# Attention and a two-expert mixture on one core: gate logits ahead of projections, choices counted by TensorE, slot arithmetic on VectorE, head loads ahead of output gathers, values written by ScalarE

## The chip, the core and the metric

The kernel runs on one core of a Trainium2 chip: TensorE (matrix products into PSUM), VectorE, ScalarE, GpSimd, SyncE (which here only issues transfers) and 16 DMA engines. The engines run their own instruction lists and meet at semaphores. The metric is device time in microseconds; three runs of the kernel before took 325.35, 326.69 and 327.25.

## The reference

The input is 4096 tokens of 128 channels. Attention here is across the 16 heads of one token, not across tokens; each token also goes through its two best of eight experts.

```python
x = L0_attn_x
xn = _layernorm(x, axis=-1)
x = x + _L0_attn_ref(xn, ...) + _L0_ffn_ref(xn, ...)
# attention: 16 heads of 8 channels, for each token
Q, K, V = ((xn @ W.T).reshape(b, s, 16, 8) for W in (Wq, Wk, Wv))
scores = jnp.einsum('bshd,bstd->bsht', Q, K) / math.sqrt(8)
out = jnp.einsum('bsht,bstd->bshd', softmax(scores), V).reshape(b, s, 128) @ Wfc.T
# experts: relu(xn @ W1 + b1) @ W2 + b2, eight of them, hidden width 512
gate_scores = softmax(xn @ Wg + bg)
topk_scores, topk_idx = jax.lax.top_k(gate_scores, 2)
top_probs = softmax(topk_scores)
out = sum of the two chosen experts' outputs, weighted by top_probs
```

## The kernel before

The order of all work is written out by hand, one list for each engine. Everything is fp32.

**Front.** Tokens come in four groups (`tile_statistics`, `mean_and_variance`, `normalised` on VectorE, L623 to L648); GpSimd raises the variance to the power -0.5 (`rstds`, L361). Between these steps GpSimd zeroes the buffers `qk` and `vb` by memset (L372 to L378). TensorE transposes the normalised tokens in eight chunks of 512 (`transpose_tokens`, L870), ScalarE copies them to `xnT`, and TensorE makes gate logits (`gate_logits`, L876) and query, key and value projections (`project`, L887) from them. Projections of chunks 0 to 3 stand among the transposes (L942 to L964), the others in the attention loop.

**Routing.** VectorE adds the gate bias and finds the best and the second-best expert of each token (L675, `largest`, `second_largest`, to L695). GpSimd makes running sums of the choices over a partition's 32 tokens (`running_choices`, L410), TensorE adds the other partitions' counts (`count_choices`, L933, in the attention loop), ScalarE copies the counts out (L583), GpSimd turns them into tiles of 256 or 128 rows for each expert and a slot for each choice (`expert_tiles`, `token_slots`, L428 to L471), and VectorE casts the slots to integers (`slot`, L727). Then GpSimd scatters the rows of tokens to their slots in DRAM, 64 indirect transfers of 128 rows (`route`, L399). `routed` counts them.

**Attention.** A chunk's projections are copied from PSUM to `stage` by ScalarE (`stage_head`), written to DRAM (`write_head`) and read back in another layout: queries and keys by eight transfers of SyncE (`load_queries_and_keys`, L283), values by eight of ScalarE (`load_values`, L543). TensorE makes scores in two halves (`pair_scores`, L902), VectorE takes maxima and differences (L749, L755), ScalarE exponentials (L549), VectorE transposes them (L762), TensorE weighs the values (`weigh_values`, L920), VectorE divides (`normalise`, L768 and L771). SyncE writes the result to DRAM (`write_outputs`, L287), gathers it in a third layout (`gather_outputs`, L294), and TensorE projects it (`project_heads`, L930). SyncE's queue is one list: a transfer that must wait for a semaphore holds all behind it. `staged`, `written`, `scores`, `on_ready`, `on_out`, `fc_mm` are these semaphores.

**Experts.** SyncE loads four sets of weights (L327), writes and gathers outputs of chunk 6, waits for `routed`, loads the first slots (L321) and the table of all rows' weights (`stage<-slots`, L338). 40 tiles follow on TensorE (L1003, L1013, L1022) with ScalarE and VectorE behind it; GpSimd scatters the weighted rows back (L506), and a tail adds them to the tokens.

## Time and profile before

| | us |
|---|---|
| median of the runs | 326.69 |
| the profiled execution's own time | 324.71 |
| its span, from first to last instruction | 322.9 |
| TensorE busy | 250.1 (77%) |
| VectorE busy | 170.1 (53%) |
| GpSimd busy | 174.6 (54%) |
| ScalarE busy | 75.9 (23%) |
| chain that ended last: TensorE, GpSimd, issue, DMA | 40%, 20%, 7%, 5% |

The span is 40 slices of 8.07 us. The front lies in the first six, attention from about 41 to 147 us, the experts from 158 us, the tail from 297 us. In the rows below, PE is TensorE, PEld its weight loads, DVE VectorE, ACT ScalarE, POOL GpSimd, SPq and ACTq the transfers that SyncE and ScalarE issue. Names such as `wb`, `stage`, `dif` or `xg` are buffers that serve several stages one after the other: `wb` holds gate logits and choices before it holds expert weights.

### The profile page before, as it was taken

How to read it: one execution, taken by the hardware profiler on the slowest of the kernel's cores; microseconds unless marked ns; L12 is line 12 of the kernel's file. 1: busy time of each engine (PE TensorE's matmuls, PEld its weight loads, DVE VectorE, ACT ScalarE, POOL GpSimd, SP SyncE). 2: the span in 40 equal slices, each digit the busy share in tenths (PEclk: the TensorE clock that was granted, in tenths of full speed). 3: DMA queues.
4: the chain of work that ended last, by engine and by line, in shares of the span. 5: the costliest groups of instructions: out<-in, count | busy, mean ns of one | idle time of the engine just before them, and what ended most of it. 6: DMA issues, size and time to landing. Idle time of an engine off the chain costs nothing.

```text
span 322.9 us, 8189 instructions
## 1 busy us (share of the span) xinstructions
PE 250.1 (77%) x3221; PEld 211.5 (65%) x3221; DVE 170.1 (53%) x418; ACT 75.9 (23%) x173; POOL 174.6 (54%) x202
## 2 busy tenths in 40 slices
PE   0089968997966869871389999999999999999000
PEld 0056844774744757761279999999999999999000
DVE  2999385364444486542074445455454445454084
ACT  1025512222211010100022424233332333332000
POOL 7788525367777777777005363554634537345300
PEclk9999997999999589997589999999999999999755
DMA  6985649786987767676977687978879878781298
GB/s 188 413 320 113 141 109 167 159 165 181 200 205 186 197 178 182 194 241 243 97 108 230 208 275 227 276 235 233 276 220 278 227 248 272 217 263 35 83 410 319
DMA packets 90198, 68.76 MB, mean 213 GB/s; under 512 B 65216, under 2 KB 74944, under 8 KB 90160
## 3 DMA queue, kind: packets, MB, share of 16 engines
q1 hardware_dynamic: 82928, 56.72, 64.1%
q0 software_dynamic: 4320, 9.15, 8.0%
q10 hardware_dynamic: 2912, 2.37, 3.1%
q8 instruction: 26, 0.43, 0.5%
q14 instruction: 12, 0.10, 0.1%
...
## 4 chain that ended last, share of the span: by engine, by line
PE 40%; POOL 20%; issue 7%; DMA 5%; DVE 5%; POOLq 0%; SPq 0%
POOL slots L399 19%; PE ps L1013 19%; PE ps L1022 19%; DMA stage<-slots 3%; PE ps L1003 2%; DVE xt L860 2%; DVE xt L858 2%; DMA vb<-ybuf 1%; DMA slots<-xrow,slot 1%; DMA ybuf<-ex,dst_of 1%; POOL ybuf L506 1%; POOLq L58 0%; PE ps L930 0%; SPq L321 0%; DVE xrow L814 0%
## 5 line engine op out<-in xcount | busy, mean ns | idle before, releaser
L506 POOL DMA_INDIRECT ybuf<-ex,dst_of x71 | 68.0, 957 | 81.0 <-DVE ex L842 66.9
L399 POOL DMA_INDIRECT slots<-xrow,slot x64 | 61.8, 966 | 21.1 <-issue 21.1
L1013 PE MATMUL ps<-dif,wb 128*128 128x256 f32 (+1 forms) x320 | 70.8, 365 | 1.4 <-DVE xrow L814 0.8
L1022 PE MATMUL ps<-wb,xrow 128*128 128x128 f32 x568 | 69.8, 275 | 0.0
L1022 PEld LDWEIGHTS ps<-wb,xrow 128*128 128x128 f32 x568 | 66.6, 192 | 0.7
L1013 PEld LDWEIGHTS ps<-dif,wb 128*128 128x128 f32 x320 | 54.5, 194 | 8.1 <-issue 1.9
L814 DVE TENSOR_SCALAR xrow<-ps,wb 128x256 f32<-128x256 f32 (+1 forms) x80 | 32.6, 449 | 41.9 <-PE ps L1013 41.9
L602 ACT ACTIVATE xrow<-ps,wb 128x256 f32<-128x256 f32 (+1 forms) x80 | 31.6, 446 | 83.2 <-PE ps L1013 83.2
L902 PE MATMUL ps<-qk 64*32 64x128 f32 x1024 | 31.7, 395 | 10.1 <-DMA qk<-qkv 10.1
L920 PE MATMUL ps<-vb,etz 128*32 128x72 f32 x1024 | 33.8, 302 | 2.7 <-DVE etz L762 2.2
L920 PEld LDWEIGHTS ps<-vb,etz 128*32 128x32 f32 x1024 | 31.2, 128 | 7.1 <-DVE etz L762 3.7
L902 PEld LDWEIGHTS ps<-qk 64*32 64x32 f32 x1024 | 22.9, 136 | 19.0 <-DMA qk<-qkv 11.8
L838 DVE TENSOR_TENSOR ex<-ps,wb 128x256 f32<-128x256 f32 (+1 forms) x40 | 15.8, 394 | 36.9 <-PE ps L1022 36.9
L887 PE MATMUL ps<-xnT,wqkv 128*128 128x512 f32 x48 | 27.4, 683 | 4.2 <-ACT stage L526 4.2
L549 ACT ACTIVATE ex<-dif 128x512 f32<-128x512 f32 x16 | 10.1, 633 | 65.1 <-DVE dif L755 44.7
L1003 PE MATMUL ps<-ident,xg 128*128 128x128 f32 x71 | 14.8, 281 | 11.0 <-DMA xg<-slots 11.0
L595 ACT COPY dif<-ps 128x256 f32<-128x256 f32 (+1 forms) x40 | 13.9, 348 | 25.4 <-PE ps L1003 23.9
L1003 PEld LDWEIGHTS ps<-ident,xg 128*128 128x128 f32 x71 | 9.9, 146 | 13.7 <-issue 11.3
L647 DVE TENSOR_SCALAR xrow<-xt,mean,rstd 128x128 f32<-128x128 f32 x32 | 18.5, 947 | 0.7 <-POOL rstd L364 0.4
L749 DVE TENSOR_REDUCE mx<-ps 128x32 f32<-128x512 f32 x16 | 10.9, 679 | 14.6 <-PE ps L902 14.6
L870 PE MATMUL ps<-ident,xrow 128*128 128x128 f32 x32 | 5.9, 314 | 16.4 <-DVE xrow L647 16.4
L842 DVE TENSOR_SCALAR ex<-ex,slot_of 128x128 f32<-128x128 f32 x71 | 17.6, 286 | 1.4
...
## 6 DMA issues: line engine op xcount, KB each, us to landing
...
xg<-slots SPq DMA_DIRECT2D x31, 128.0 KB, 4.1
...
```

Source lines behind the costliest of these rows:

```text
L399: pool.indirect_dma_start(out=slots, out_offset=bass.IndirectOffsetOnAxis(ap=slot[:, k, t:t + 1], axis=0), in_=xrow[:, t, :], in_offset=No ...
L506: pool.indirect_dma_start(out=ybuf, out_offset=bass.IndirectOffsetOnAxis(ap=dst_of[:, at + n:at + n + 1], axis=0), in_=ys[:, u % RING, n, ...
L602: nc.scalar.activation(hT[:, r, j, 0:n], p_h[j][:, 0:n], ACT.Relu, bias=wb[:, r, b1_at + j:b1_at + j + 1]).then_inc(h_act, 1)
L647: last = v.tensor_scalar(xrow[:, t, 0:DM], xt[:, t, :], mean[:, t:t + 1], rstd[:, t:t + 1], ALU.subtract, ALU.mult)
L814: v.tensor_scalar(hT[:, r, j, 0:n], p_h[j][:, 0:n], wb[:, r, b1_at + j:b1_at + j + 1], 0.0, ALU.add, ALU.max).then_inc(h_vec, 1)
L842: last = v.tensor_scalar(ys[:, r, n, :], ys[:, r, n, :], slot_of[:, 2, at + n:at + n + 1], None, ALU.mult)
L887: mm(to, wqkv[:, k, :], xnT[:, m * CH:(m + 1) * CH], start=True, stop=True).then_inc(proj_mm, 1)
L902: last = mm(p_s[32 * c:32 * c + 32, 2 * h + a, at:at + NJ * H], qk[rows, b, 1 - pg:3 - pg, :, g].rearrange("p a h -> p (a h)"), qk[rows, b ...
L920: last = mm(p_o[32 * r:32 * r + 32, e, s * REGIONS * VW:(s + 1) * REGIONS * VW], etz[:, b, s // 2, blk, pg:pg + 2, :].rearrange("p k i -> ...
L1003: last = nc.tensor.transpose(p_x[:, n * P:(n + 1) * P], xg[:, r, n, 0:DM], ident[:])
L1013: mm(p_h[j][:, 0:n], wb[:, r, w1_at + j * P:w1_at + (j + 1) * P], xgT[:, r, 0:n], start=True, stop=True).then_inc(h_mm, 1)
L1022: last = mm(p_y[u % 2][:, n * DM:(n + 1) * DM], hT[:, r, j, n * P:(n + 1) * P], wb[:, r, w2_at + j * DM:w2_at + (j + 1) * DM], start=(j == ...
```

## The change

- TensorE makes all gate logits behind the first chunk's projections; projections of chunks 1 to 3 follow.
- GpSimd's running sums go. TensorE adds the choices of all partitions for each (token, expert) column (`sum_choices`), ScalarE spreads the two sums over 128 columns, and three products with constant tables (`carry`, `upper`) give each choice's rank and the totals (`count_choices`). GpSimd makes the tables in the front, where five `iota` constants (not shown) now stand too; its weights (`signed_weights`) no longer run step by step.
- Tiles and slots are computed on VectorE, from PSUM, ahead of attention's first maxima; before, these steps stood on GpSimd and between attention's steps on VectorE.
- GpSimd's memsets of `qk` and `vb`: one of `qk`'s halves is zeroed by ScalarE, one of `vb`'s by VectorE at the very start, the rest by GpSimd, mostly behind the last normalisation.
- SyncE loads a chunk's queries and keys ahead of the gather of outputs, in two halves with the write of outputs between them; head writes follow.
- Values are written to DRAM by ScalarE (`write_values`) from chunk 1 on.

TensorE's front list is shown in its order further below. The diff, cut to its core:

```diff
             def write_heads_of(m):
-                for k in range(3):
+                for k in range(3 if m == 0 else 2):
...
             write_heads_of(0)
-            sp.wait_ge(qk_zero, 2)
+            sp.wait_ge(qk_zero[0], 1)
             load_queries_and_keys(0)
             write_heads_of(1)
+            write_heads_of(2)
+            sp.wait_ge(qk_zero[1], 3)
             load_queries_and_keys(1)
-            write_heads_of(2)
             write_heads_of(3)
-            load_queries_and_keys(2)
-            write_heads_of(AHEAD)
             for m in range(NC - 1):
-                later = m + AHEAD + 1
+                if m + 2 < NC:
+                    load_queries_and_keys(m + 2, range(0, NJ // 2))
                 if m > 0:
                     write_outputs(m - 1)
-                if later < NC:
-                    write_head(later, 0)
-                    write_head(later, 1)
+                if m + 2 < NC:
+                    load_queries_and_keys(m + 2, range(NJ // 2, NJ))
+                if m + AHEAD < NC:
+                    write_heads_of(m + AHEAD)
                 if m > 0:
                     gather_outputs(m - 1)
-                if m + 3 < NC:
-                    load_queries_and_keys(m + 3)
-                if later < NC:
-                    write_head(later, 2)
...
             g.memset(zeros, 0.0).then_inc(fill_ready, 1)
-            g.memset(qk[:, 0], 0.0).then_inc(qk_zero, 1)
+            g.memset(qk[:, 1, 3:3 + NJ // 2], 0.0).then_inc(qk_zero[1], 1)
             rstds(0)
-            g.memset(qk[:, 1], 0.0).then_inc(qk_zero, 1)
+            g.iota(rank[:], [[-1, E]], base=E, channel_multiplier=0, **exact).then_inc(const, 1)
+            g.memset(ones[:], 1.0).then_inc(const0, 1)
+            pool.wait_ge(const0, 3)
+            g.affine_select(out=upper[:], in_=ones[:], compare_op=ALU.is_gt, fill=0.0, base=0,
+                            pattern=[[1, P]], channel_multiplier=-1).then_inc(carry_ready, 1)
+            g.affine_select(out=lower, in_=ones[:, 0:E * E].rearrange("p (a b) -> p a b", b=E), compare_op=ALU.is_gt, fill=0.0, base=0,
+                            pattern=[[1, E], [-1, E]], channel_multiplier=0).then_inc(lower_ready, 1)
+            pool.wait_ge(mod_ready, 1)
+            for k in range(2):
+                g.affine_select(out=carry[:, k], in_=mod_e[:].unsqueeze(1).to_broadcast([P, NT + 1, E]), compare_op=ALU.is_gt, fill=0.0,
+                                base=-k * P, pattern=[[E, NT + 1], [1, E]], channel_multiplier=-1).then_inc(carry_ready, 1)
             rstds(1)
-            g.memset(vb[:, 0], 0.0).then_inc(vb_zero, 1)
...
             rstds(2)
-            g.memset(vb[:, 1], 0.0).then_inc(vb_zero, 1)
             rstds(3)
+            pool.wait_ge(xn_ready, NC)
+            g.memset(vb[:, 1], 0.0).then_inc(vb_zero[1], 1)
+            g.memset(qk[:, 1, 0:3], 0.0).then_inc(qk_zero[1], 1)
+            g.memset(qk[:, 1, 3 + NJ // 2:], 0.0).then_inc(qk_zero[1], 1)
             g.memset(etz[:, :, :, :, 1, :].rearrange("p a b n k -> p (a b n) k"), 0.0).then_inc(etz_zero, 1)
...
-            def running_choices():
...
+            def write_values(m):
+                slot_ = m % STAGES
+                act.wait_ge(staged, 3 * m + 3)
+                act.dma_start(qkv[m, 2].rearrange("(b p x) -> p b x", b=REGIONS, p=P),
+                              stage[:, slot_, 2, :].rearrange("p (b x) -> p b x", b=REGIONS)).then_inc(written[slot_], 16)
...
+            act.wait_ge(fill_ready, 1)
+            stack = qk[:, 0].rearrange("p k h g -> p (k h g)")
+            for at in range(0, stack.shape[1], 1024):
+                n = min(1024, stack.shape[1] - at)
+                last = nc.scalar.copy(stack[:, at:at + n], zeros[:, 0:n])
+            last.then_inc(qk_zero[0], 1)
             transposed_tokens(0)
             transposed_tokens(1)
             stage_heads(0)
-            transposed_tokens(2)
-            stage_heads(1)
-            transposed_tokens(3)
-            stage_heads(2)
-            transposed_tokens(4)
-            transposed_tokens(5)
-            stage_heads(3)
-            transposed_tokens(6)
-            transposed_tokens(7)
-            act.wait_ge(vb_zero, 2)
-            load_values(0)
+            for c in range(2, NC):
+                transposed_tokens(c)
+            stage_head(1, 0)
             act.wait_ge(gexp_in, 1)
             nc.scalar.activation(c2, g1, ACT.Exp).then_inc(gexp, 1)
+            stage_head(1, 1)
+            stage_head(1, 2)
             act.wait_ge(gexp_in, 2)
             nc.scalar.activation(gm[:, 5, :], gm[:, 2, :], ACT.Exp).then_inc(gexp, 1)
+            write_values(1)
+            stage_head(2, 0)
+            stage_head(2, 1)
+            act.wait_ge(sum_mm, 1)
+            nc.scalar.copy(spread, p_sums.unsqueeze(2).to_broadcast([P, 2, P])).then_inc(sums_spread, 1)
+            act.wait_ge(gexp_in, 3)
+            nc.scalar.activation(gm[:, 4, :], gm[:, 3, :], ACT.Exp).then_inc(gexp, 1)
+            stage_head(2, 2)
+            write_values(2)
+            act.wait_ge(vb_zero[0], 1)
+            load_values(0, range(0, 4))
+            stage_heads(3)
+            write_values(3)
+            load_values(0, range(4, REGIONS))
             exps(0, 0)
             stage_heads(AHEAD)
             exps(0, 1)
-            act.wait_ge(gexp_in, 3)
-            nc.scalar.activation(gm[:, 4, :], gm[:, 3, :], ACT.Exp).then_inc(gexp, 1)
+            write_values(AHEAD)
+            act.wait_ge(vb_zero[1], 1)
...
+                    write_values(later)
...
+            v.memset(vb[:, 0], 0.0).then_inc(vb_zero[0], 1)
+            dve.wait_ge(ident_ready, 1)
+            v.tensor_reduce(mod_e[:], ident[:].rearrange("p (t e) -> p e t", e=E), AX.X, ALU.add).then_inc(mod_ready, 1)
...
-                v.tensor_tensor(g3, over_t(rank[:]), over_e(a), ALU.is_equal).then_inc(choices_ready, 1)
+                step(v.tensor_tensor(g3, over_t(rank[:]), over_e(a), ALU.is_equal))
+                v.tensor_tensor(choices, g2, g3, ALU.add).then_inc(choices_ready, 1)
...
+            def expert_tiles():
+                magic = 8388608.0
+                pairs_of, singles_of = tiles_of[:, 0, :], tiles_of[:, 1, :]
+                dve.wait_ge(count_mm, 1)
+                v.tensor_scalar(pairs_of, totals, 0.5, 1.0 / ST, ALU.subtract, ALU.mult).then_inc(dv, 1)
...
+                step(v.tensor_scalar(singles_of, totals, (P - 1) / 2.0, 1.0 / P, ALU.add, ALU.mult))
+                step(v.tensor_scalar(tiles_of[:], tiles_of[:], magic, None, ALU.add))
+                step(v.tensor_scalar(tiles_of[:], tiles_of[:], magic, None, ALU.subtract))
+                step(v.scalar_tensor_tensor(singles_of, pairs_of, -float(SH), singles_of, ALU.mult, ALU.add))
+                dve.wait_ge(lower_ready, 1)
+                step(v.tensor_tensor(terms, tiles_of[:].unsqueeze(2).to_broadcast([P, 2, E, E]),
+                                     lower.unsqueeze(1).to_broadcast([P, 2, E, E]), ALU.mult))
+                step(v.tensor_reduce(before[:], terms, AX.X, ALU.add))
+                step(v.tensor_tensor(ends[:], before[:], tiles_of[:], ALU.add))
+                step(v.scalar_tensor_tensor(to_single[:], ends[:, 0, :], float(SH), before[:, 1, :], ALU.mult, ALU.add))
+                v.tensor_scalar(to_single[:], to_single[:], -float(P), float((BLOCKS - 1) * P), ALU.mult, ALU.add).then_inc(dv, 1)
...
+            def token_slots():
+                choices_before = earlier.rearrange("p (t e) -> p t e", e=E)
+                v.scalar_tensor_tensor(lg, over_t(tiles_of[:, 0, :]), float(ST), choices_before, ALU.mult, ALU.is_le).then_inc(dv, 1)
...
+                step(v.scalar_tensor_tensor(choices, over_t(before[:, 0, :]), float(ST), choices_before, ALU.mult, ALU.add))
+                step(v.tensor_tensor(lg, lg, over_t(to_single[:]), ALU.mult))
+                step(v.tensor_tensor(choices, choices, lg, ALU.add))
                 dve.wait_ge(rows_ready, 1)
-                dve.wait_ge(counts_copied, 1)
-                dve.wait_ge(paired_ready, 1)
-                v.tensor_tensor(lg, earlier.rearrange("p (t e) -> p t e", e=E), over_t(paired[:]), ALU.is_ge).then_inc(unpaired_ready, 1)
-            def token_slots():
-                dve.wait_ge(slot_sums, 2)
-                v.tensor_reduce(gm[:, 2, :], g2, AX.X, ALU.add).then_inc(dv, 1)
...
-                step(v.tensor_reduce(gm[:, 3, :], g3, AX.X, ALU.add))
+                both = gate[:, 2:4]
+                step(v.tensor_tensor(both, both, choices.unsqueeze(1).to_broadcast([P, 2, NT, E]), ALU.mult))
+                step(v.tensor_reduce(gm[:, 2:4, :], both, AX.X, ALU.add))
                 v.tensor_copy(slot[:], gm[:, 2:4, :]).then_inc(slot_ready, 1)
...
             largest()
             second_largest()
+            top_difference()
+            token_weights()
+            expert_tiles()
+            token_slots()
             dve.wait_ge(etz_zero, 1)
             for k in range(NC):
                 maxima(k, 0)
                 differences(k, 0)
-                if k == 0:
-                    top_difference()
                 transposed(k, 0)
-                if k == 2:
-                    token_slots()
                 if k > 0:
                     normalise(k - 1)
                 maxima(k, 1)
                 differences(k, 1)
-                if k == 0:
-                    token_weights()
                 if k > 2:
                     add_attention(k - 3)
                 transposed(k, 1)
-                if k == 1:
-                    behind_pairs()
...
+            def sum_choices():
+                pe.wait_ge(choices_ready, 1)
+                pe.wait_ge(const0, 3)
+                pairs_te = choices.rearrange("p t e -> p (t e)")
+                for k in range(2):
+                    last = mm(p_sums[:, k:k + 1], pairs_te[:, k * P:(k + 1) * P], ones[:, 0:1], start=True, stop=True)
+                last.then_inc(sum_mm, 1)
             def count_choices():
-                pe.wait_ge(m_ready, 1)
-                pe.wait_ge(const, 2)
-                so_far = runs[:, 1]
-                mm(p_earlier, upper[:], choices.rearrange("p t e -> p (t e)"), start=True, stop=False)
-                mm(p_earlier, ones[:], so_far[:, pad - 1:pad - 1 + NT, :].rearrange("p t e -> p (t e)"), start=False, stop=True)
-                mm(p_totals, ones[:], so_far[:, pad + NT - 1, :], start=True, stop=True).then_inc(count_mm, 1)
+                pe.wait_ge(carry_ready, 3)
+                pe.wait_ge(sums_spread, 1)
+                mm(p_counts, spread[:, 0], carry[:, 0].rearrange("p t e -> p (t e)"), start=True, stop=False)
+                mm(p_counts[:, 0:NT * E], upper[:], choices.rearrange("p t e -> p (t e)"), start=False, stop=False)
+                mm(p_counts, spread[:, 1], carry[:, 1].rearrange("p t e -> p (t e)"), start=False, stop=True).then_inc(count_mm, 1)
...
                 weigh_values(m)
-                if m == 0:
-                    count_choices()
```

TensorE's list in the front, before, from the gate logits of chunk 1 on (L870 transposes, L876 gate logits, L887 projections):

```order
L876 MATMUL ps<-wgs,xnT 128x8 [waits xnT_ready]
L876 MATMUL ps<-wgs,xnT 128x8 x3
L887 MATMUL ps<-xnT,wqkv 128x512
L887 MATMUL ps<-xnT,wqkv 128x512 [waits staged] x2
L870 MATMUL ps<-ident,xrow 128x128 [waits xnT_ready,xn_ready]
L870 MATMUL ps<-ident,xrow 128x128 x3
L876 MATMUL ps<-wgs,xnT 128x8 [waits xnT_ready]
L876 MATMUL ps<-wgs,xnT 128x8 x3
L887 MATMUL ps<-xnT,wqkv 128x512 [waits staged] x3
L870 MATMUL ps<-ident,xrow 128x128 [waits xnT_ready,xn_ready]
L870 MATMUL ps<-ident,xrow 128x128 x3
L876 MATMUL ps<-wgs,xnT 128x8 [waits xnT_ready]
```

The same engine now, from the transposes of chunk 7 on (L843 transposes, L849 gate logits, L860 projections, L912 the column sums, L919 the first counting product):

```order
L843 MATMUL ps<-ident,xrow 128x128 [waits xnT_ready,xn_ready]
L843 MATMUL ps<-ident,xrow 128x128 x3
L849 MATMUL ps<-wgs,xnT 128x8 [waits xnT_ready]
L849 MATMUL ps<-wgs,xnT 128x8 x3
L849 MATMUL ps<-wgs,xnT 128x8 [waits xnT_ready]
L849 MATMUL ps<-wgs,xnT 128x8 x3
L860 MATMUL ps<-xnT,wqkv 128x512
L860 MATMUL ps<-xnT,wqkv 128x512 [waits staged] x4
L912 MATMUL ps<-ones,wb 128x1 [waits const0,choices_ready]
L912 MATMUL ps<-ones,wb 128x1
L860 MATMUL ps<-xnT,wqkv 128x512 [waits staged]
L919 MATMUL ps<-wb 128x264 [waits sums_spread,carry_ready]
```

Projections of chunks 1 to 3 have moved behind the last gate logits, and the two new steps of counting stand between those of chunk 2.

SyncE's list in attention before, from the write of chunk 0's outputs on:

```order
L287 DMA o_heads<-on 128x512 [waits on_ready]
L267 DMA qkv<-stage 128x16x32 [waits staged] x2
L294 DMA oT<-o_heads 128x4x64 [waits on_out0]
L294 DMA oT<-o_heads 128x4x64
L283 DMA qk<-qkv 16x2x512 [waits written1,scores]
L283 DMA qk<-qkv 16x2x512 x7
L270 DMA qkv<-stage 128x8x64 [waits staged]
L287 DMA o_heads<-on 128x512 [waits on_ready]
```

SyncE's list now, from the head loads of chunk 3 on (L286 loads, L290 write of outputs, L270 head writes, L297 gather):

```order
L286 DMA qk<-qkv 16x2x512 [waits written0,scores]
L286 DMA qk<-qkv 16x2x512 x3
L290 DMA o_heads<-on 128x512 [waits on_ready]
L286 DMA qk<-qkv 16x2x512 [waits written0,scores]
L286 DMA qk<-qkv 16x2x512 x3
L270 DMA qkv<-stage 128x16x32 [waits staged] x2
L297 DMA oT<-o_heads 128x4x64 [waits on_out0]
L297 DMA oT<-o_heads 128x4x64
L286 DMA qk<-qkv 16x2x512 [waits written1,scores]
```

The eight head loads have moved ahead of the gather, and the write of outputs lies between their halves.

VectorE's list around attention's first maxima (L749), before:

```order
L695 TENSOR_TENSOR wb<-rank,gm 128x256 [waits dv]
L749 TENSOR_REDUCE mx<-ps 128x32 [waits scores,etz_zero]
L755 TENSOR_TENSOR dif<-ps,mx 128x512 [waits mx_ready]
L701 TENSOR_REDUCE gm<-wb 128x32 [waits choices_ready,gexp]
L702 RECIPROCAL gm<-gm 128x32 [waits dv]
L703 TENSOR_SCALAR gm<-gm 128x32 [waits dv]
L704 TENSOR_TENSOR gm<-gm 128x32 [waits dv]
L762 STREAM_TRANSPOSE etz<-ex 128x16x2x16 [waits ex_ready]
L749 TENSOR_REDUCE mx<-ps 128x32 [waits scores]
L755 TENSOR_TENSOR dif<-ps,mx 128x512 [waits mx_ready]
```

And now, where the first maxima are L726:

```order
L689 TENSOR_SCALAR to_single<-to_single 128x8 [waits dv]
L695 SCALAR_TENSOR_TENSOR wb<-tiles_of,ps 128x256
L697 SCALAR_TENSOR_TENSOR wb<-before,ps 128x256
L698 TENSOR_TENSOR wb<-wb,to_single 128x256 [waits dv]
L699 TENSOR_TENSOR wb<-wb 128x256 [waits dv]
L702 TENSOR_TENSOR wb<-wb 128x512 [waits rows_ready,dv]
L703 TENSOR_REDUCE gm<-wb 128x64 [waits dv]
L704 CAST slot<-gm 128x64 [waits dv]
L726 TENSOR_REDUCE mx<-ps 128x32 [waits scores,etz_zero]
L732 TENSOR_TENSOR dif<-ps,mx 128x512 [waits mx_ready]
```

The whole slot arithmetic, to the cast, has moved ahead of the first maxima.

## Rows read from the trace of the kernel before

**Rows 1.** Chain that ended last, in order of time (start, us, what)

```profile
72.78 1.25 POOL slots L399
...
152.87 2.59 DMA slots<-xrow,slot
...
156.39 8.11 DMA stage<-slots
```

**Rows 2.** Windows: PE, PEld, DVE, ACT, POOL busy, granted clock, DMA share, GB/s

```profile
80.00:95.00 15.00, 12.10 (x286) 8.67 (x278) 6.50 (x10) 2.92 (x5) 11.34 (x13) 1.00 0.91 208
200.00:296.00 96.00, 96.00 (x687) 89.65 (x686) 47.25 (x138) 32.59 (x86) 48.12 (x51) 1.00 0.78 236
```

**Rows 3.** Timeline of routing: start, us, engine, line, op, shapes, [idle before]

```profile
46.39 0.68 DVE L749 TENSOR_REDUCE mx<-ps 128x32 f32<-128x512 f32 x1
...
59.88 0.70 PE L938 MATMUL ps<-wb,upper 128*128 128x256 f32 x2
...
71.72 0.20 DVE L727 CAST slot<-gm 128x64 uint32<-128x64 f32 x1
```

**Rows 4.** Timeline at the end of attention

```profile
126.83 1.19 DVE L771 TENSOR_TENSOR on<-ps,rec 128x256 f32<-128x256 f32 x2
...
157.88 0.66 PE L1003 MATMUL ps<-ident,xg 128*128 128x128 f32 x2 [10.96 <-DMA xg<-slots]
```

**Rows 5.** Timeline of SyncE's queue at the end of attention

```profile
133.53 0.51 SPq L287 DMA_DIRECT2D o_heads<-on  x1
136.58 1.85 SPq L294 DMA_DIRECT2D oT<-o_heads  x2
139.51 3.74 SPq L327 DMA_DIRECT2D wb<-in_wpack  x4
143.30 0.65 SPq L287 DMA_DIRECT2D o_heads<-on  x1
151.47 0.93 SPq L294 DMA_DIRECT2D oT<-o_heads  x2
```

**Rows 6.** Costliest groups on the page: count, busy, mean ns, idle before

```profile
L647 DVE TENSOR_SCALAR xrow<-xt,mean,rstd 128x128 f32<-128x128 f32 x32 | 18.5, 947 | 0.7 <-POOL rstd L364 0.4
```

**Rows 7.** Timeline of the front

```profile
5.60 1.65 DVE L626 BATCH_NORM_STATS2 dif<-xt 128x6 f32<-128x128 f32 x8 [5.60 <-DMA xt<-in_x]
...
9.87 4.79 POOL L374 MEMSET qk<- 128x5632 f32 x1
9.95 5.36 DVE L647 TENSOR_SCALAR xrow<-xt,mean,rstd 128x128 f32<-128x128 f32 x4
...
16.31 1.10 DVE L647 TENSOR_SCALAR xrow<-xt,mean,rstd 128x128 f32<-128x128 f32 x4
...
18.38 1.71 PE L876 MATMUL ps<-wgs,xnT 128*128 128x8 f32 x8
...
19.95 4.50 PE L887 MATMUL ps<-xnT,wqkv 128*128 128x512 f32 x6
...
24.29 0.60 PE L870 MATMUL ps<-ident,xrow 128*128 128x128 f32 x4
...
24.72 0.96 PE L876 MATMUL ps<-wgs,xnT 128*128 128x8 f32 x8
...
41.02 0.42 DVE L675 TENSOR_TENSOR wb<-ps,bgs 128x256 f32<-128x256 f32 x1 [5.84 <-PE ps L876]
```

**Rows 8.** Timeline of one chunk's exponential and SyncE's transfers

```profile
76.92 0.63 ACT L549 ACTIVATE ex<-dif 128x512 f32<-128x512 f32 x1 [2.85 <-DVE dif L755]
...
77.92 3.67 SPq L267 DMA_DIRECT2D qkv<-stage  x2
...
85.15 5.72 SPq L283 DMA_DIRECT2D qk<-qkv  x8
```

**Rows 9.** Waits of the whole run: us in total, times, longest us

```profile
PE ps L902 <- DMA qk<-qkv: 10.1, 5, 2.9
...
PE ps L930 <- DMA oT<-o_heads: 2.7, 1, 2.7
```

162 lines of the change are left out of this document (48 added, 114 removed).

## The prediction

> **What bounds the kernel now.** I read the chain that ended last first. It runs through GpSimd from 72.78 us, the first of 64 scatters of token rows into slots, to the last at 152.87, whose rows land 2.59 later, at 155.47 [rows 1]. That instant, from here on T, releases the slot loads and the table of row weights (stage, 8.11 us). Behind that table TensorE is busy without a gap (96.00 of the 96 us from 200 on [rows 2]), so every microsecond taken from T is taken from the run, and what ends later than T gains nothing. The scatters follow each other by (152.87 - 72.78) / 63 = 1.27 us, and their start hangs on one event: the cast that writes `slot` at 71.72 [rows 3].
>
> Next I asked what is late second, since a much earlier T only uncovers it. TensorE had finished attention at 157.88 - 10.96 = 146.9 and then waited for a slot load [rows 4]. SyncE had its own tail: o_heads(5) at 133.53, its gather at 136.58, the first four expert weights from 139.51, o_heads(6) at 143.30, its gather only at 151.47 [rows 5]. The loads of slots stand behind that gather in the queue, so with T free of scatters it would still be about 152.4. Routing alone is thus worth only 3 us. The rest must come from attention and SyncE's queue.
>
> **The front.** VectorE's 32 normalisations take 18.5 us together [rows 6], though four of them undisturbed take 1.10 [rows 7]: 32 x 0.275 = 8.8. The excess of 9.7 falls where a GpSimd memset runs: four take 5.36 beside one of 4.79 [rows 7]. The change puts most of these memsets behind the last normalisation, one on ScalarE, and one on VectorE ahead of the inputs. VectorE's memset has no row; GpSimd writes 5632 elements in 4.79, so 4608 would be 3.9. VectorE waits for x until 5.60 anyway [rows 7]; I take 0, bounds 0 and 2 (half GpSimd's rate: 7.8 - 5.6). ScalarE's zeroing is 5632 elements, eleven times a 512-element exponential of 0.63 [rows 8] or 6.9 at most, in a stretch where ScalarE has no other work before the first transposes near 12: 0, or 1 if it begins a little late. GpSimd's tables stand between two rstd steps; if they hold VectorE like a memset, some 2 us, still hidden, as follows.
>
> Normalisation would thus end near 26. TensorE is then late: its first projection, at 19.95 before, moves up by the 4.3 that the first four normalisations lose, less 0.6 for the pace of transposes, so to 16.3, and takes 4.50 to 20.8. Behind it come 6 transpose groups of 0.60 and 7 gate groups of 0.96 [rows 7], 10.3 us, since the other projections now follow: gates done at 31.1, against 41.02 when VectorE took them up before. VectorE's choice of two experts took 46.39 - 41.02 = 5.37 for 12 instructions [rows 3, 7]; with one more, 5.8: choices at 37.0.
>
> The table of choices is then counted: a column sum, a spread by ScalarE and two hops, 1.0 together; three matrix products of about 0.65 (0.70 for the one that exists [rows 3]), 1.9; so 39.9. VectorE's slot arithmetic: ten small instructions of about 0.23 (0.20 and a step; the cast of rows 3), 2.3; four of 256 elements at 0.45 (5.37 / 12), 1.8; two of 512 at 0.68 [rows 3] and the cast, 1.7. `slot` stands at 45.7, against 71.92. First scatter 0.86 later, as before, at 46.6; last lands at 46.6 + 80.1 + 2.6 = 129.3. Routing stops being the bound by more than 10 us. GpSimd's own chain of prefix sums and small steps goes; its weights (3 instructions) stand beside VectorE's arithmetic.
>
> One unknown: GpSimd's late memsets, 4608 + 3584 + 1024 elements, take 7.8 us at the rate above, from 26 to 33.8, and VectorE's choosing starts beside them at 31.1. If they hold it as they hold a normalisation, that costs up to 2.7; if not, 0. No row shows an instruction with two inputs beside a memset; the nearest is the normalisation's hold. I take 0, since choosing has hardly an instruction of the normalisation's kind, and keep 2.7. The Trainium skill, SBUF — State Buffer, "Who interferes with whom", says that a VectorE instruction with two SBUF inputs is held only by a GpSimd instruction that reads SBUF, so a memset would cost nothing here.
>
> **Attention's start.** Before, the first maximum is at 46.39 with half the routing behind it. Now all of it stands ahead, to 45.7, and TensorE's scores wait until ScalarE has staged chunk 3: after the count at 39.9 TensorE projects it, while ScalarE issues one value write and four value loads (about 0.6 each) and then copies three times 0.6, to 44.7; the first scores are two microseconds more, 46.7. The front's gain is spent exactly here: attention starts as before, 0, bounds -3 and +2.7. Other new waits are met early: SyncE's for zeroed keys (33 at the latest, its loads are due at 38), ScalarE's for zeroed values (30, due at 55), TensorE's for `slot` before its first output projection (46, due near 90).
>
> **Attention's pace.** SyncE is the queue that is late: in one chunk two head writes take 3.67 and eight head loads 5.72 of issue alone [rows 8], with a gather between them, and it stands waiting between o_heads and its gather. TensorE waits 10.1 us in five places for head loads and 2.7 once for a gather [rows 9]. Loads ahead of gathers, with o_heads written between their halves, should remove these: 12.8. Against it: ScalarE now waits for its own copy before it issues the value write (an exponential and a copy, 1.2), in chunks 5, 6 and 7 on the loop from exponential to staging to projection: 3.6. And the DMA engines are busy 0.91 of the stretch 80 to 95 [rows 2]: 13.65 of 15 us is transfer time, so of the longest wait, 2.9 [rows 9], which lies there, about 1.4 can go and 1.5 stay; with some of the chunk before, 2. Net 12.8 - 3.6 - 2 = 7.2. Bounds: 0 (the transfers take what the order gives) and 12.8.
>
> The page DMA: Bandwidth & Descriptors of the Trainium skill, "Issuing engines are not separate DMA queues", speaks against this part: all issuers feed the same 16 engines and another issuer saves only issue time. That is the first rival below.
>
> **The sum.** Normalisation of chunk 5 ends at 126.83 + 1.19 = 128.0 [rows 4]; o_heads(5) went out 5.5 later because SyncE was behind. With 7.2 off, 120.8, and SyncE on time: write to gather 3.05 and gather to weights 2.93 [rows 5] give weights at 126.9; four take 3.74; o_heads(6) at 130.7, its landing and gather 151.47 - 143.30 = 8.2 later, 138.9, 0.93 more: T at 139.8, where TensorE ends attention too (146.9 - 7.2 = 139.7). T moves by 155.5 - 139.8 = 15.7; I take 15 for small losses. The profiled run took 324.71 (its span 322.9 and 1.8 around it), 2.0 under the median 326.69: 309.7 there, 311.7 for the median.
>
> **Rivals.**
> 1. DMA engines set the pace, attention stays at its own speed. For: 0.91 above. Against: the late part of attention has gaps and the waits have an order as their cause. SyncE is still on time, so T is 7.2 later than in the sum, 147.0: gain 8.5, 318.2.
> 2. TensorE sets the pace: all 12.8 come back and the value writes hide. For: ScalarE has long idle stretches. T at 139.8 - 5.6 = 134.2, still behind the scatters' 129.3: gain 21, 305.7.
> 3. TensorE stays at its lower level through the front: its first gate group, at 18.38 after an idle start, took 1.71 against 0.96 later [rows 7], which is 1.2 against 2.4 GHz; it has two idle stretches near 34 and 42 now. Then 10.3 becomes 18.5, counts 1.9 more, projections 2 to 3: 13 later, T near 153: gain 2.5, 324.2.
> 4. Slower: ScalarE's queue becomes the bound. Each value write holds all behind it (value loads, exponentials, staging). If its issue takes 3.67 (the two head writes of rows 8), with 1.2 of waiting and eight loads behind it each 0.3 slower, a chunk loses 7.3; over chunks 4 to 7, 29. Taking off the 12.8, T is 16 past rival 1's 147.0, 163: 7.7 slower, 334. It decides from (12.8 + 8.5) / 4 = 5.3 per chunk.
>
> **Chances.** Forecast 0.46, rival 1 0.20, rival 2 0.19, rival 3 0.09, rival 4 0.06. The range 303.5 to 321 takes in the first three with 2 to 3 us on either side for the start's bounds; 3 and 4 are left out. Half a per cent, 1.6 us, is what can be told from no change here: faster 0.90, same 0.04, slower 0.06.
>
> **What would show it.** Normalisations near 0.28 throughout; gate logits taken up near 31; `slot` near 46; the last scatter landing near 130 with the slot loads released by SyncE's gather and not by it; first maximum near 46.5; few waits for head loads; weights near 127; the stage load near 141. The forecast is wrong if the first maximum comes after 51, if waits for head loads stay near 10 us, or if ScalarE's copies start late behind a value write.

## The result and the profile after

The changed kernel took 311.79 us in the median of four runs (309.55 to 314.31), the kernel before beside it 326.50. The ratio is 0.953, 95% interval 0.944 to 0.962. The runs fall into two pairs, 309.55 and 310.0, 313.58 and 314.31; the profile is of the slowest, which the ratio leaves out (as it does any run over 1.5% above the fastest of its kernel), and its instants are set against a forecast of 309.7 for a profiled execution. A second set of six runs gave 314.86 (313.10 to 316.93) and a ratio of 0.965 (0.961 to 0.968). The same code thus moved by 1.2% from set to set. Below, times are compared within a set, and where a comparison crosses sets the text says so.

| | before | after |
|---|---|---|
| profiled execution, its span | 324.71, 322.9 | 314.31, 312.6 |
| cast of `slot` starts | 71.72 | 45.84 |
| last scatter issued | 152.87 | 126.86 |
| first maximum of attention | 46.39 | 47.84 |
| first slot load issued (T) | 155.47 | 144.47 |
| third tile's hidden layer starts | 168.81 | 158.21 |

The span lost 10.3 us, T 11.0, the start of the third tile 10.6: the gain is T's move. The chain that ended last no longer runs through GpSimd (20% before, 1% now). This line is from the page of the changed kernel:

```profile
PE 59%; DMA 13%; DVE 9%; SPq 6%; ACTq 5%; issue 4%; ACT 2%; POOL 1%; POOLq 0%; DVEq 0%
```

VectorE's timeline after, the rows that answer [rows 3, 6, 7] (start, us, engine, line, op):

```profile
1.83 3.90 DVE L604 MEMSET vb<- 128x4608 f32 x1 [1.83 <-issue]
...
10.14 1.51 DVE L601 TENSOR_SCALAR xrow<-xt,mean,rstd 128x128 f32<-128x128 f32 x4
...
12.96 1.10 DVE L601 TENSOR_SCALAR xrow<-xt,mean,rstd 128x128 f32<-128x128 f32 x4
...
23.82 2.14 DVE L601 TENSOR_SCALAR xrow<-xt,mean,rstd 128x128 f32<-128x128 f32 x8 [0.43 <-POOL rstd L364]
30.72 0.42 DVE L632 TENSOR_TENSOR wb<-ps,bgs 128x256 f32<-128x256 f32 x1 [4.75 <-PE ps L849]
...
31.64 0.43 DVE L636 TENSOR_TENSOR wb<-wb,gm 128x256 f32<-128x256 f32 x1
...
34.84 0.71 DVE L650 TENSOR_TENSOR wb<-wb,rank 128x256 f32<-128x256 f32 x1
...
45.84 0.20 DVE L704 CAST slot<-gm 128x64 uint32<-128x64 f32 x1
47.84 0.69 DVE L726 TENSOR_REDUCE mx<-ps 128x32 f32<-128x512 f32 x1 [1.80 <-PE ps L875]
```

The first four normalisations stand beside GpSimd's small tables and take 1.51, all others at most 1.10 for four; the 5.36 of [rows 7] is gone. GpSimd's late memsets lie beside VectorE's choosing, in GpSimd's timeline:

```profile
26.03 3.94 POOL L394 MEMSET vb<- 128x4608 f32 x1 [2.24 <-DVE xrow L601]
...
31.22 1.81 POOL L396 MEMSET qk<- 128x2048 f32 x1
...
34.58 1.45 POOL L411 COPY vb<-own 128x512 f32<-128x512 f32 x2
...
46.99 1.23 POOL L417 DMA_INDIRECT slots<-xrow,slot  x1 [5.50 <-DVE slot L704]
```

SyncE's queue at the end of attention, which answers [rows 5]:

```profile
127.60 0.33 SPq L290 DMA_DIRECT2D o_heads<-on  x1
129.94 1.55 SPq L297 DMA_DIRECT2D oT<-o_heads  x2
132.58 4.72 SPq L327 DMA_DIRECT2D wb<-in_wpack  x4
137.35 0.43 SPq L290 DMA_DIRECT2D o_heads<-on  x1
143.48 0.94 SPq L297 DMA_DIRECT2D oT<-o_heads  x2
144.47 1.02 SPq L321 DMA_DIRECT2D xg<-slots  x2
145.53 0.47 SPq L338 DMA_DIRECT2D stage<-slots  x1
```

The slot loads now follow the gather of chunk 6 by 0.05 us, 17.6 us after the last scatter was issued: SyncE's turn releases them. The gather in turn comes 6.1 us behind the o_heads write, whose landing it waits for.

Two sets of waits (total, times, longest), of TensorE from 46 to 150 us and of ScalarE from 46 to 100, stand against [rows 9]:

```profile
PE ps L860 <- ACT stage L461: 6.4, 5, 3.5
...
PE ps L875 <- DMA qk<-qkv: 1.5, 1, 1.5
```

```profile
ACT ex L490 <- DMA qkv<-stage: 7.6, 2, 4.3
...
ACT stage L461 <- DMA qkv<-stage: 5.2, 2, 3.3
```

TensorE's waits for head loads went from 10.1 to 1.5. In their place ScalarE's exponentials and staging copies come late, and TensorE waits 6.4 for its copies (4.2 before). The view puts ScalarE's idle time down to head writes (before, 2.2 us for its copies and none for its exponentials), but its timeline shows something else: from its value write to the exponential, ScalarE issues four value loads. From 50 to 104 us four of them took 3.0 us on average, against 2.5 in values_by_sync (below), where SyncE writes the values.

```profile
68.14 0.39 ACTq L474 DMA_DIRECT2D qkv<-stage  x1
68.63 3.68 ACTq L484 DMA_DIRECT2D vb<-qkv  x4
72.41 0.64 ACT L490 ACTIVATE ex<-dif 128x512 f32<-128x512 f32 x1 [4.30 <-DMA qkv<-stage]
```

### The profile page after: what moved, and what is told of

Read it like the earlier page. It is cut to its first block, busy times and chain, and to the rows that moved or that the text cites. A ratio compares the mean times of both kernels' runs of the same rounds, so it can differ in the third digit from the quotient of the medians.

```text
span 312.6 us, 8198 instructions
## 1 busy us (share of the span) xinstructions
PE 253.1 (81%) x3225; PEld 212.4 (68%) x3225; DVE 170.5 (55%) x434; ACT 81.4 (26%) x179; POOL 154.3 (49%) x171
## 4 chain that ended last, share of the span: by engine, by line
PE 59%; DMA 13%; DVE 9%; SPq 6%; ACTq 5%; issue 4%; ACT 2%; POOL 1%; POOLq 0%; DVEq 0%
PE ps L989 19%; PE ps L998 19%; PE ps L875 5%; PE ps L860 5%; PE ps L893 4%; ACTq L484 4%; DMA vb<-ybuf 3%; DMA o_heads<-on 3%; DMA stage<-slots 3%; PE ps L849 2%; PE ps L979 2%; DMA qkv<-stage 2%; SPq L286 2%; DMA vb<-qkv 1%; ACT stage L461 1%
## 5 line engine op out<-in xcount | busy, mean ns | idle before, releaser
L875 PE MATMUL ps<-qk 64*32 64x128 f32 x1024 | 32.7, 394 | 4.5 <-ACT stage L464 3.1
L860 PE MATMUL ps<-xnT,wqkv 128*128 128x512 f32 x48 | 29.2, 724 | 6.4 <-ACT stage L461 6.4
L490 ACT ACTIVATE ex<-dif 128x512 f32<-128x512 f32 x16 | 10.1, 633 | 61.0 <-DVE dif L732 33.1
L860 PEld LDWEIGHTS ps<-xnT,wqkv 128*128 128x128 f32 x48 | 9.1, 217 | 16.6 <-ACT stage L461 8.9
L726 DVE TENSOR_REDUCE mx<-ps 128x32 f32<-128x512 f32 x16 | 10.9, 683 | 17.0 <-PE ps L875 13.3
L739 DVE STREAM_TRANSPOSE etz<-ex 128x512 f32<-128x512 f32 x16 | 11.4, 711 | 14.2 <-ACT ex L490 7.6
L815 DVE TENSOR_SCALAR ex<-ex,slot_of 128x128 f32<-128x128 f32 x71 | 17.6, 286 | 1.4
L843 PE MATMUL ps<-ident,xrow 128*128 128x128 f32 x32 | 6.0, 318 | 13.0 <-DVE xrow L601 13.0
L461 ACT COPY stage<-ps 128x512 f32<-128x512 f32 x16 | 9.2, 587 | 25.5 <-PE ps L860 12.3
## 6 DMA issues: line engine op xcount, KB each, us to landing
xg<-slots SPq DMA_DIRECT2D x31, 128.0 KB, 4.2
```

Source lines behind the costliest of these rows:

```text
L815: last = v.tensor_scalar(ys[:, r, n, :], ys[:, r, n, :], slot_of[:, 2, at + n:at + n + 1], None, ALU.mult)
L860: mm(to, wqkv[:, k, :], xnT[:, m * CH:(m + 1) * CH], start=True, stop=True).then_inc(proj_mm, 1)
L875: last = mm(p_s[32 * c:32 * c + 32, 2 * h + a, at:at + NJ * H], qk[rows, b, 1 - pg:3 - pg, :, g].rearrange("p a h -> p (a h)"), qk[rows, b ...
```

## The experiments

Ratios are to the kernel before, run beside each set; each set ran on a chip of its own. T and the start of the third tile are from one profiled execution of each.

| set | run | median us | ratio (95%) | T | third tile |
|---|---|---|---|---|---|
| 1 | after_again | 314.86 | 0.965 (0.961-0.968) | 143.34 | 157.06 |
| 1 | values_by_sync | 315.99 | 0.968 (0.964-0.971) | 144.53 | 158.38 |
| 1 | loads_not_ahead | 322.18 | 0.987 (0.984-0.990) | 150.11 | 163.97 |
| 1 | slots_early | 314.61 | 0.964 (0.960-0.968) | 136.94 | 158.07 |
| 2 | values_sync_tables_moved | 313.56 | 0.961 (0.956-0.965) | 143.44 | 157.40 |
| 2 | routing_alone | 325.10 | 0.993 (0.989-0.997) | 156.63 | 170.40 |
| 2 | before_loads_ahead | 326.47 | 0.999 (0.996-1.003) | 155.59 | 169.00 |
| 2 | early_heads_late | 311.00 | 0.949 (0.944-0.954) | 137.11 | 154.34 |
| 3 | all_edits | 310.95 | 0.952 (0.948-0.957) | 137.38 | 153.94 |
| 3 | tables_moved | 310.92 | 0.955 (0.951-0.959) | 140.28 | 154.09 |
| 3 | routing_scatters_late | 322.85 | 0.987 (0.982-0.992) | 155.49 | 169.49 |
| 3 | heads_late_alone | 315.46 | 0.962 (0.956-0.969) | 143.67 | 156.95 |

**The changed kernel again.** 

> The changed kernel once more, unaltered, for a second trace and as the bar for the runs beside it. Its first times lay between 309.55 and 314.31 us, with the profiled execution at 314.31. If the spread is in the attention stage (the loads of the values, which ScalarE issues behind the value write), two traces differ in when the scores of chunk 7 start (128.69 us in the first) and agree in the front (first slot cast at 45.84) and in the steady stage of the experts. If it is in the experts' stage, they agree up to there. Time expected 309.5 to 314.5, ratio to the kernel before 0.948 to 0.963.

Its median, 314.86, and its ratio, 0.965, both lie above the upper ends. The front agrees with the first trace to 0.7 us (cast at 45.14), the scores of chunk 7 start at 127.55 against 128.69, T is 1.1 earlier; the experts' stage is alike. Two traces say where the profiled runs part, not why one set is slower.

**Order alone and routing alone.** Three runs undo parts. `loads_not_ahead`:

```diff
...
-                if m + 2 < NC:
-                    load_queries_and_keys(m + 2, range(0, NJ // 2))
+                later = m + AHEAD + 1
                 if m > 0:
                     write_outputs(m - 1)
-                if m + 2 < NC:
-                    load_queries_and_keys(m + 2, range(NJ // 2, NJ))
-                if m + AHEAD < NC:
-                    write_heads_of(m + AHEAD)
+                if later < NC:
+                    write_heads_of(later)
                 if m > 0:
                     gather_outputs(m - 1)
+                if m + 3 < NC:
+                    load_queries_and_keys(m + 3)
```

> The changed kernel with SyncE's order of before in the attention loop: outputs, head writes, gather, and only then all eight head loads of the chunk after next but one; the value writes stay with ScalarE and the routing on VectorE. Theory A (the gain is that SyncE reaches the slot loads earlier, and the order does that): SyncE's writes of outputs fall behind by the 5 us that eight loads take to issue, TensorE's waits for head loads come back (8 to 10 us in sum), the slot loads go from 144.5 us to 148 to 150, and the time rises by 4 to 6 us to 315 to 318. Rival B (ScalarE's queue sets the pace of attention by now, and the order of the loads is worth nothing): slot loads at 144 to 146, time within 1.5 us of the changed kernel.

T (150.11) and the time go as theory A, and by more: 7.3 us over the changed kernel beside it. One step of theory A missed: TensorE's waits for head loads came to 4.0, not 8 to 10. Attention's last output product starts at 145.32, against 142.82 in after_again, but o_heads(5) goes out at 133.22 instead of 126.48: the order pays mostly by keeping SyncE on time at the end. `routing_alone` also gives the value writes back to SyncE as the last of each round; `before_loads_ahead` puts the new order of SyncE into the kernel before.

> The changed kernel's front and routing (gates first, counting by tables on TensorE, slot arithmetic on VectorE, memsets moved) with SyncE's whole order of before: head loads behind the gathers and the value writes on SyncE as the last of each round. Theory A (routing only lifts the bound by the scatters; SyncE then bounds the slot loads): scatters start at 47 us and end by 130, slot loads at 150 to 153 us instead of 155.5, TensorE's first slot transpose at 152 to 155, time 4 to 6 us below the kernel before, ratio 0.981 to 0.988. Rival B (the routing brings the whole gain and the order nothing): ratio 0.960 to 0.970. Rival C (routing without the order brings nothing): ratio above 0.994.

> The kernel before with one part of the change: SyncE's order in the attention stage (half of the head loads ahead of each write of outputs, half behind it, then the head writes, then the gather). Value writes stay on SyncE, front and routing stay as before. Theory A (before, the slot loads wait for the last scatter at 155.5 us and for nothing of SyncE's): attention may end 2 to 6 us earlier, the slot loads stay at 155 to 156 us and the time stays within 1 us of the kernel before, ratio 0.997 to 1.003. Rival B (the order alone brings gain, the scatters were not what held): slot loads at 148 to 152, ratio 0.98 to 0.99.

The order alone brings nothing, the routing alone 0.7%, both together 3.2% even without the value writes on ScalarE (values_by_sync, of another set). The order alone is theory A of its run; the routing alone, at 0.993, falls between theories A and C. They lift two bounds on the same instant, T, and the later one decides. With the order alone it is the scatters, in the chain of before_loads_ahead (start, us, what), while TensorE waits 13.3 us for slots (second fence: its waits):

```profile
152.00 0.96 POOL slots L395
...
153.26 2.32 DMA slots<-xrow,slot
...
155.59 0.36 SPq L317
```

```profile
PE ps L999 <- DMA xg<-slots: 13.3, 1, 13.3
```

With the routing alone it is SyncE. The last scatter goes out at 125.59, yet T is 156.63, later than the 150 to 153 expected, behind SyncE's gather at 155.65; TensorE waits longer for head loads than before (10.1). This execution took 326.24, above its kernel's median, while the profile of before is of one below its own (324.71); so T is later here although the median is lower. TensorE's waits in routing_alone:

```profile
PE ps L874 <- DMA qk<-qkv: 17.2, 6, 4.9
```

**Do the early scatters slow attention?** In routing_alone, GpSimd holds its first scatter:

```diff
             pool.wait_ge(filled, 32)
+            pool.wait_ge(scores, 5)
```

> The kernel with the routing alone (SyncE's whole order of before, value writes on SyncE) and one wait more: GpSimd holds its first scatter until TensorE has done the first half of the scores of chunk 2, at about 69 us instead of 47. Reason: with the routing alone attention went slower than in the kernel before under the same order of SyncE (first maximum of chunk 7 at 137.74 us against 132.82). Theory A (scatters that run beside the first chunks crowd their loads and writes on the DMA engines): chunks 1 and 2 go as fast as or faster than in the kernel before (second maximum of chunk 2 by 74 us instead of 78.60), chunk 7's first maximum comes at 131 to 134, and the last scatter ends at about 152, so the slot loads stay at 152 to 156. Rival B (something else of the new front slows it, as the third head write or ScalarE's order): the maxima stay within 1.5 us of those with the routing alone.

Neither theory holds: from attention's first maximum to the second of chunk 2 it took 27.4 us, against 33.9 with early scatters. But attention began 5.6 later (50.30 against 44.73, TensorE being at 0.50 of its clock from 30 to 36 us in that run), which may have given the loads a lead; chunk 3 began level (85.64 and 85.67) and chunk 7 at 136.38, so that early scatters cost pace is not shown. What makes routing_alone's attention slower than before's is not settled.

**The value writes.** `values_by_sync`:

```diff
-                for k in range(3 if m == 0 else 2):
+                for k in range(3):
                     write_head(m, k)
...
-                    write_values(later)
```

> The changed kernel with the value writes given back to SyncE, each behind the two head writes of its chunk; the loads ahead and the routing stay. Theory A (the value write on ScalarE's queue gave back what the head loads ahead had gained in the attention stage): four value loads take 2.2 to 2.7 us again instead of 3.2 to 3.8, ScalarE's exponentials and staging copies come earlier, the scores of chunk 7 start at 125 to 127 us instead of 128.7, and the time falls by 2 to 4 us against the changed kernel, to about 308 to 309. Rival B (the write costs the same wherever it is issued, because the DMA engines are what is busy): the scores of chunk 7 stay within 1 us and SyncE, which now waits for the third staging copy ahead of each gather, writes o_heads and gathers oT 1 to 3 us later: time unchanged or up to 3 us longer.

The time is rival B's; in the trace theory A holds first and then stops. Chunk 4's second maximum began at 97.98 instead of 104.34. That pair overstates it: six traces with the value writes on ScalarE, in code that is the same up to there, have 100.00 to 104.80 (mean 102.7), and three with them on SyncE 97.61 to 99.12 (98.2). ScalarE's queue thus costs some 4.4 us by then, of which 1.8 lie ahead of attention's first maximum. But chunk 5's first began at 114.30, against 113.30. Between them VectorE builds the experts' tables in `stage`, which still holds staged heads. VectorE's timeline of values_by_sync, then of the changed kernel:

```profile
109.64 0.75 DVE L705 TENSOR_TENSOR stage<-pair_of,ends 128x568 f32<-128x568 f32 x1 [8.84 <-DMA qkv<-stage]
```

```profile
109.47 0.75 DVE L710 TENSOR_TENSOR stage<-pair_of,ends 128x568 f32<-128x568 f32 x1 [1.84 <-DMA qkv<-stage]
```

VectorE's list waits there until the last head writes, those of chunk 7, have landed. In nine of the traces with the tables in `stage`, the kernel before among them, chunk 5 begins between 113.3 and 114.9, although chunk 4's second maximum lies anywhere from 97.1 to 106.4; only the two with routing alone begin later. Whatever the first five chunks gain ends at this wait. In five traces whose code is the changed kernel's up to there, VectorE stood there 1.4 to 5.2 us. Why the last writes land no earlier is open: SyncE issues them from about 99 to 105 us, back to back with other transfers, and the DMA engines are 0.83 to 0.92 busy from 67 to 108 us in the two traces of the changed kernel; no run separates the two.

The waits for head loads also change with the issuer of the value writes: with the new routing and the new order they are 10.3 to 10.9 us in the three runs with SyncE, values_by_sync among them, and 0.4 to 4.5 in the six with ScalarE. They are 4.0 in before_loads_ahead (order alone) and 4.0 in loads_not_ahead (old order, ScalarE). So their fall from 10.1 to 1.5 is not the work of the order alone.

**Without that wait.** `tables_moved` builds them over the transposed tokens, which are dead after the last projection; `values_sync_tables_moved` also has the value writes on SyncE.

```diff
-        spare = stage[:].rearrange("p s k n -> p (s k n)")
+        spare = xnT[:]
...
-                for slot_ in range(STAGES):
-                    dve.wait_ge(written[slot_], 48 * len(range(slot_, NC, STAGES)))
+                dve.wait_ge(proj_mm, 3 * NC)
```

> The changed kernel with one edit: the expert tables built in the place of the transposed tokens, without VectorE's wait for the last writes of staged heads; the value writes stay with ScalarE. VectorE stood 1.4 to 1.8 us there in the changed kernel, against 8.84 us with the value writes on SyncE. Theory A (with ScalarE's queue as the bound of the first five chunks there is little behind that wait): chunk 5 starts 1 to 2 us earlier, the slot loads less than 1.5 us, time within 1.5 us of the changed kernel, ratio 0.959 to 0.968. Rival B (that wait alone is what levels the kernels): ratio 0.950 to 0.956.

> The changed kernel with two edits: the value writes on SyncE again, and the expert tables of chunk 4 kept where the transposed tokens lay, so that VectorE no longer waits for the last writes of staged heads before it builds them. Reason: with the value writes on SyncE alone the second maximum of chunk 4 began at 97.98 us instead of 104.34, and then VectorE stood 8.84 us until the writes of chunk 7's heads had landed, after which all was as before the edit. Theory A (ScalarE's queue costs attention 6 us, and the wait for those writes hides it): chunk 5's first maximum starts at 106 to 108 us instead of 114.3, attention's last output product at 137 to 139 instead of 142.8 to 144, the slot loads at 138, and the time is 4 to 6 us under that of the changed kernel, a ratio to the kernel before of 0.945 to 0.953 where the changed kernel beside it had 0.965. Rival B (the DMA engines limit the second half, whoever waits): chunk 5 starts up to 6 us earlier but then waits for its loads, the end of attention comes less than 2 us earlier, ratio 0.958 to 0.966.

The ratio of `tables_moved`, 0.955, lies in rival B's range, but the gain is not clear: heads_late_alone of the same set has 0.962 (medians 310.92 and 315.46; the intervals overlap by 0.003), and the changed kernel's own first set had 0.953. VectorE and SyncE in its timelines:

```profile
102.74 0.71 DVE L709 TENSOR_TENSOR xnT<-pair_of,ends 128x568 f32<-128x568 f32 x1
...
107.37 0.67 DVE L725 TENSOR_REDUCE mx<-ps 128x32 f32<-128x512 f32 x1
```

```profile
132.06 0.66 SPq L290 DMA_DIRECT2D o_heads<-on  x1
139.30 0.93 SPq L297 DMA_DIRECT2D oT<-o_heads  x2
140.28 1.03 SPq L321 DMA_DIRECT2D xg<-slots  x2
```

Chunk 5 begins 6 us earlier and T is 140.28; the prediction had 139.8. Part of this is a quick execution: chunk 4's second maximum was at 100.00 before the edit could act, against 104.34 in after_again, and chunk 5 begins 7.4 behind it. At after_again's pace the same 7.4 would put chunk 5 at 111.7, 1.6 before the 113.3 of after_again. With the value writes on SyncE chunk 5 begins earlier still, at 105.46, but then TensorE waits for head loads, as its timeline shows, and T is 143.44: rival B of that run. Whether SyncE's queue or the DMA engines (0.88 to 0.89 busy from 95 to 120 us there) make the loads late is not shown.

```profile
103.33 1.98 PE L869 MATMUL ps<-qk 64*32 64x128 f32 x64 [3.77 <-DMA qk<-qkv]
...
117.06 2.08 PE L869 MATMUL ps<-qk 64*32 64x128 f32 x64 [4.05 <-DMA qk<-qkv]
```

**Slot loads ahead of the last gather.** `slots_early` moves two slot loads and the table:

```diff
             write_outputs(NC - 2)
-            gather_outputs(NC - 2)
             sp.wait_ge(routed, 16 * TOP * NT)
             load_slots(0)
             load_slots(1)
             sp.dma_start(metas, slots_v[:, :, DM:ROW]).then_inc(metas_in, 16)
+            gather_outputs(NC - 2)
```

> The changed kernel with one edit: at the end of attention SyncE issues the first two slot loads and the load of the slot table between the write of chunk 6's outputs and the gather of them, instead of behind the gather, which waits about 6 us for that write to land. Theory A (the last scatter has landed at 129 to 130 us, so what the slot loads wait for at 144.47 us is SyncE's turn alone): they are issued at 138 us, without a wait for the scatters, TensorE's first slot transpose starts as attention ends, at 145.8 instead of 147.5 us, VectorE's slot weights no longer wait for the table (done at 153.7 instead of 156.3), and the time falls by 2 to 3 us. Rival B (the loads only crowd the last chunk's loads on the DMA engines): the end of attention moves out by as much as the loads move in, time within 1 us of the changed kernel. Rival C (the scatters hold the slot loads after all): they stay at 144 us or later and nothing changes.

T moved to 136.94 without a wait for scatters, so rival C falls, and TensorE starts its first slots right behind attention. The time stayed: TensorE's list has chunk 6's output product behind the first two tiles' slots, and the gather for it now takes 6.28 us to issue behind the table. SyncE's timeline, then TensorE's:

```profile
136.35 0.55 SPq L290 DMA_DIRECT2D o_heads<-on  x1
136.94 1.28 SPq L321 DMA_DIRECT2D xg<-slots  x2
...
143.24 6.28 SPq L297 DMA_DIRECT2D oT<-o_heads  x2
```

```profile
144.69 0.38 PE L979 MATMUL ps<-ident,xg 128*128 128x128 f32 x2
...
151.88 2.08 PE L903 MATMUL ps<-wfc,oT 128*128 128x128 f32 x8 [4.06 <-DMA oT<-o_heads]
```

`early_heads_late` takes all four slot loads ahead and moves that product from TensorE's first round of experts to its third (chunk 7's from the third to the fifth); `heads_late_alone` moves only the products; `all_edits` adds the two edits of values_sync_tables_moved to early_heads_late.

```diff
-            project_heads(NC - 2)
...
                 if u == 3:
+                    project_heads(NC - 2)
+                if u == 5:
                     project_heads(NC - 1)
```

> The changed kernel with the four slot loads and the slot table ahead of the gather of chunk 6's outputs, and with the products of chunks 6 and 7 by TensorE (and their additions on VectorE) moved from the first and third round of the experts' stage to rounds 3 and 5. Reason: with the slot loads early alone, TensorE's first slot transpose began at 144.69 instead of 146.5 us, but its product of chunk 6 stood second in line and waited 4.06 us for a gather that now took 6.28 us to issue. Theory A (that wait alone ate the gain): no such wait, the hidden layer of the third tile starts at 153 instead of 157 to 158 us, time 3.5 to 5.5 us below the changed kernel, ratio to the kernel before 0.947 to 0.955. Rival B (VectorE's slot weights or the loads of the third tile bind at once at the same time): ratio 0.960 to 0.966.

> The changed kernel with the products of chunks 6 and 7 and their additions moved to rounds 3 and 5 of the experts' stage, and SyncE's order left as it is (slot loads behind the gather of chunk 6). It tells apart what brought the gain of early_heads_late. Theory A (the early slot loads bring it, the later products only keep the gather's wait out of the way): time within 1.5 us of the changed kernel, ratio 0.960 to 0.967. Rival B (the products themselves were in the way): ratio 0.950 to 0.956.

> The changed kernel with all edits that the earlier runs spoke for: value writes on SyncE, expert tables where the transposed tokens lay (no wait for the last head writes), the four slot loads and the slot table ahead of the gather of chunk 6, the products of chunks 6 and 7 in rounds 3 and 5 of the experts' stage. Theory A (with the slot loads early, attention's own end is the bound, and the first two edits move that by 1 to 4 us): slot loads issued at 135 to 137 us, first slot transpose on TensorE at 142 to 144 instead of 146.5, time 1 to 4 us under early_heads_late (ratio 0.9494), so a ratio of 0.938 to 0.947. Rival B (the slot and weight loads crowd the last chunk's loads, and what attention gains is given back): within 0.003 of 0.9494.

Theory A for the first two: 0.949 with both edits, 0.962 with the products alone (of two sets; the intervals do not touch). The start of the third tile, 154.34 against 157 to 158, shows the gain too, although 0.949 is not clear of the changed kernel's first set (0.944 to 0.962). TensorE's timeline of early_heads_late has attention's last weighing at 141.34; in the two traces of the changed kernel it starts at 138.70 and 140.41:

```profile
141.34 4.22 PE L894 MATMUL ps<-vb,etz 128*32 128x72 f32 x128 [3.47 <-issue]
145.50 1.16 PE L904 MATMUL ps<-wfc,oT 128*128 128x128 f32 x8
146.49 0.38 PE L980 MATMUL ps<-ident,xg 128*128 128x128 f32 x2
...
154.34 1.97 PE L990 MATMUL ps<-dif,wb 128*128 128x256 f32 x8
```

`all_edits` is rival B: 0.952, within 0.003 of early_heads_late, which ran in another set. tables_moved with the early slot loads, but the value writes on ScalarE, was not run.

## Why the prediction was right, and where it was not

- **Bound and second bound: right.** Scatters hold T, SyncE stands right behind them: before_loads_ahead shows the first (T 155.59), routing_alone the second, though at 156.6 rather than the 152.4 read off the rows. "Routing alone is worth only 3 us" measured 2 (0.7%).
- **Front and routing: right.** Normalisation ends at 25.96 (26), gates are taken up at 30.72 (31.1), `slot` is cast at 45.84 (45.7), the first scatter goes out at 46.99 (46.6), VectorE's memset took 3.90 (3.9). The unknown of the late memsets measured nothing: VectorE's instructions with two SBUF inputs took 0.42 to 0.43 beside them, and one took 0.71 (0.42 in the kernel before) beside GpSimd's copy at 34.58, which reads SBUF. That agrees with the Trainium skill, SBUF — State Buffer, "Who interferes with whom", as the prediction cited it.
- **Attention's start: 1.1 late** (47.84 for 46.7), inside its bounds; ScalarE's first four value loads took 4.1 us to issue, not four times 0.6.
- **Attention's pace: the step that failed.** Forecast net 7.2. Chunk 5's normalisation, from which the sum counts, ends at 127.57 against 128.0; the scores of chunk 7 start at 128.69 against 130.65, and the last output product at 144.53 against 145.76: 0.4 to 2, or 1.9 to 3.4 counted from the first maximum, which came 1.45 later than before. TensorE's head-load waits fell as said (10.1 to 1.5) but other waits took their place, so counting them as time gained was the error. The term for ScalarE was 3.6 and measured some 4.4 by chunk 4, by the issue of its value loads rather than by the wait for its own copy; ScalarE's late copies were one of the prediction's own signs of being wrong. And one term was missing: VectorE's wait for the last head writes before the tables. VectorE already stood 2.1 us idle at this step in the trace of before, though no releaser is named there. In nine traces it holds chunk 5 at 113 to 115 whatever comes ahead, and in the one execution without it and with the value writes on ScalarE, itself a quick one, T is 140.28.
- **SyncE on time: right, then late.** o_heads(5) went out with the end of its normalisation (127.60, 5.9 earlier than before), but the four weights took 4.72 instead of 3.74. T's move of 11.0 is 5.5 from SyncE being on time, 3.0 from the scatters no longer holding the loads behind the gather, 2.0 because the next gather follows its o_heads write after 6.1 instead of 8.2, and only 0.4 from attention, its later start included. T at 144.47, not 139.8, is the missing pace, 6.8 at o_heads(5), less what quicker round trips gave back. The profiled execution, 314.31 for 309.7, is late by the same 4.6.
- **The median**, 311.79 for 311.7, is luck: two of its four runs lie 4 us under the profiled one, and the second set gave 314.86.
- **Rivals.** 1 (attention unchanged, T 147.0, 318.2) describes attention better than the forecast does; the quicker round trip takes T from there to 144.47. Its cause, the DMA engines, is neither shown nor excluded: the wait before the tables is what holds chunk 5, and busy DMA engines may be why it ends so late. 3, the lower clock, happens in part. In the changed kernel's first profile TensorE was granted 1.00 from 10 to 42 us; in all_edits, where TensorE's own instructions are the same up to there, it was at the lower of its two levels (0.50) from 30 to 36 us, behind transposes and gate groups of eight columns. Attention's first maximum came at 47.93 there all the same. Windows of the changed kernel, then of all_edits (PE, PEld, DVE, ACT, POOL, clock, DMA share, GB/s):

```profile
30.00:36.00 6.00, 5.01 (x16) 2.27 (x15) 4.94 (x11) 3.33 (x7) 5.79 (x8) 1.00 0.47 110
```

```profile
30.00:36.00 6.00, 6.00 (x15) 3.79 (x16) 3.54 (x8) 1.14 (x3) 5.79 (x8) 0.50 0.35 86
```

- 4, ScalarE's queue, is real at some 4.4 us by chunk 4, not 29. The Trainium skill, DMA: Bandwidth & Descriptors, "Issuing engines are not separate DMA queues", says that another issuer saves only issue time. In time that agrees here (0.965 with the value writes on ScalarE, 0.968 on SyncE, overlapping intervals); in the traces the issuer decides who waits.
